# A decoder layer on one core: the loops over pairs of head groups and pairs of chunks, written out instead of looped

## The chip, the cores and the metric

The kernel runs on one core of one Trainium2 chip. The metric is the device time of one execution in microseconds (us). Its engines are TensorE (PE in the profile; PEld are its weight loads), VectorE (DVE), ScalarE (ACT), GpSimd (POOL) and SyncE (SP), which here only issues transfers.

## What is computed

Two sequences of 2048 rows with 512 features go through one decoder layer: causal self-attention with 16 heads of 32, cross-attention to 77 context rows, and a mixture of 8 experts of which each row takes 2, each with a residual and a layer norm:

```python
x = _layernorm(x + attn_ref(x, Wqkv, Wout, bout))             # causal, 16 heads
x = _layernorm(x + xattn_ref(x, ctx, ctx, mask, Wq, bq, ...)) # 77 context rows
x = _layernorm(x + ffn_ref(x, w1, b1, w2, b2, centroids, w_route))
...
logits = cos_scores + route_scores
gates = _top_k_softmax(logits, 2)
h = jax.nn.gelu(jnp.einsum('bsd,edh->bseh', x, w1) + b1, approximate=False)
expert_out = jnp.einsum('bseh,ehd->bsed', h, w2) + b2
out = jnp.einsum('bse,bsed->bsd', gates, expert_out)
```

## The kernel before, in words

It is written engine by engine: each engine has a program of its own, and semaphores order them. There are three blocks, one after the other.

`project` (to about 280 us) makes queries, keys and values and writes them to memory. It is straight code and the change doesn't touch it.

`self_attention` works on 8 *head groups* (2 sequences x 4 groups of 4 heads), numbered here from 0. The work of a group is cut into 160 *units* (a chunk of 512 queries, a tile of 128 keys, a head): TensorE makes scores (L865), ScalarE their exponentials (L762), TensorE the products with the values (L885). Beside them, for the group's next chunks, TensorE makes untransposed scores (L851) of which VectorE takes the row maxima (L804, L808). GpSimd adds the exponentials up (L637); TensorE turns the totals into softmax sums, ScalarE evicts those (L772, four times per group, once per chunk of queries), SyncE moves them (L698), VectorE inverts them (L822), GpSimd scales the output with them (L647), ScalarE makes its upper half (L777) and GpSimd the lower one (L652). Every engine runs the same function `step(i, s, ...)` over a common count of units `s`, so that the order of the work on each is fixed by hand. Two groups are a *lap*. `laps` (L506 and following) runs the first 52 units (`TAIL`) as straight code, then a loop of `LAPS - 1` = 3 turns of 320 units, and then the last lap as straight code with what remains. Each turn begins and ends at unit 52 of an even group: its first at group 0, the branch back at groups 2 and 4, the exit at group 6. From there group 6 and group 7 are straight code. In the last lap SyncE also issues the first rows for the second half (L941, L942).

`chains` does the rest for 8 *chunks* of 512 rows. A *slot* (`slot`) runs the chain of one chunk, from the output projection ("out") over cross-attention to the gates, and between its stages the expert units of the chunk before, which fill TensorE (L1429 makes nearly all products of both; `fps` are those of the experts, `cps` those of the chain). `run` does one slot as straight code, then a loop of `LOOPED` = 3 turns with two slots each, then the last two slots as straight code (the last without a chain). SyncE has its own loop (L1115) of the same three turns. The branches back lie behind the second slot of the first and second turn. The stages that the prediction speaks of: "out" (its first product, into `cps` from `wout_p_hi`), "turn1" (the rows are transposed, L1452, and cut into an upper part by ScalarE, L1177, and a lower by VectorE, L1236), "query" (L1429 from `wq_p_hi`), "out2" (the second output projection, 48 products in a row), and the gates' transposes (L1498). The bias rows are added by GpSimd (L1129), and VectorE cuts the hidden units (L1380).

In a loop, a wait is made against a value that depends on the turn. `Count.at` gives it:

```python
    def at(self, lap, k):

        return (lap + 1) * self.per + k + 1
```

With `lap` the loop's register this is worked out by a register instruction ahead of the wait; with `lap` a number it is a constant. The same holds for addresses such as `bass.ds(b * T + c * CH, CH)` in the transfers.

Of the kernel before, what the change touches and what calls it, by code (L numbers as in the profile page):

```python
# [57 lines left out]
def start_stored(sp, *rings):  # L58

    for ring in rings:
        for s in ring:
            sp.sem_inc(s, 1)

def stored_at(n):

    return 16 * n + 1
# [333 lines left out]
def self_attention(nc, S, x_rows, q_parts, k_parts, v_rows, o_parts, inv_rows):  # L402
# [11 lines left out]
    LAPS = GROUPS // 2  # L414
# [38 lines left out]
    def schedule():  # L453
# [18 lines left out]
        def done(u, lead):  # L472
            t = spent[u % NVU] + lead + (u // NVU) * ends[-1]
            laps, rest = divmod(t, ends[-1])
            return int(laps) * NAUX + sum(e <= rest + 1e-9 for e in ends)
# [30 lines left out]
    def laps(engine, step):  # L506

        for s in range(TAIL):  # L510
            step(0, s, 0, None)
        with engine.Fori(0, LAPS - 1) as i:
            for s in range(TAIL, TAIL + 2 * NVU):
                step(i, s, None, None)
        for s in range(TAIL, TAIL + 2 * NVU):
            step(LAPS - 1, s, None, 2 * NVU)
# [26 lines left out]
    with ExitStack() as stack:  # L543
# [52 lines left out]
        def _(pool):  # L596
# [25 lines left out]
            def step(i, s, first, end):  # L622
# [27 lines left out]
                if c is not None:  # L650
                    pool.wait_ge(o_hi_done.sem, o_hi_done.at(i, c))
                    nc.gpsimd.tensor_tensor(o_out[:, c % 2, 1], o_sb[:], o_out[:, c % 2, 0],  # L652
                                            ALU.subtract).then_inc(split_done.sem, 1)

            laps(pool, step)

        @block.sync
# [280 lines left out]
def load_rows(sp, S, x_rows, o_parts, n):  # L938

    rows = bass.ds(n * CH, CH)  # L940
    sp.dma_start(S["x1"][:], x_rows[rows, :].rearrange("(j p) d -> p j d", p=P)).then_inc(S["x_loaded"], 16)  # L941
    sp.dma_start(S["oT"][:], o_parts[:, :, rows].rearrange("s (t p) n -> p s t n", p=P)).then_inc(S["oT_loaded"], 16)  # L942

def chains(nc, W, S, weights, x_rows, o_parts, mask, k_blocks, v_ctx, out):
# [26 lines left out]
    for e in range(E + 1):  # L972
        UNITS += [("hidden", e, n) for n in range(2) if e < E]
        UNITS += [("bias", 0, j) for j in range(TT) if e == 1] + [("expert", e - 1, j) for j in range(TT) if e > 0]
    NUNIT = len(UNITS)
    F_USES = ["act" if kind == "hidden" else "dve" for kind, _, _ in UNITS]
    assert 2 * NUSE % CB == 0 and 2 * NUNIT % FB == 0

# [6 lines left out]
    LOOPED = (NC - 2) // 2  # L985
# [10 lines left out]
    def nth(uses, k):  # L996

        return uses[:k].count(uses[k])

    with ExitStack() as stack:  # L1000
# [47 lines left out]
        def at(c, i, u, k):  # L1048

            return c.at(i, u * (c.per // 2) + k)  # L1050

        def chunk(i, u):
            return 2 * i + u + 1
# [18 lines left out]
        def run(engine, slot, weights_used=False):  # L1072
            slot(-1, 1, with_experts=False)
            if weights_used:
                engine.wait_ge(w_loaded, 16 * len(weights))
            with engine.Fori(0, LOOPED) as i:
                slot(i, 0)
                slot(i, 1)
            slot(LOOPED, 0)
            slot(LOOPED, 1, with_chain=False)  # L1080
# [7 lines left out]
        @block.sync  # L1088
        def _(sp):
            def load_context(n):  # L1090

                b = n // CPB
                sp.dma_start(keys[:].rearrange("p g n -> p (g n)"), k_blocks[bass.ds(b, 1)].rearrange(
                    "b p n -> (b p) n")).then_inc(kv_loaded, 16)
                sp.dma_start(vals[:], v_ctx[bass.ds(b, 1)].rearrange("b p n -> (b p) n")).then_inc(kv_loaded, 16)
                sp.dma_start(mask_sb[:], mask[bass.ds(b, 1)].rearrange("b a c s -> (b a c s)").partition_broadcast(
                    P)).then_inc(kv_loaded, 16)

            def load_next(i, u):

                sp.wait_ge(dve_read.sem, at(dve_read, i, u, nth(USES, AT_O + TT - 1)))
                load_rows(sp, S, x_rows, o_parts, chunk(i, u) + 1)
                load_context(chunk(i, u) + 1)

            def store(i, u):
                sp.wait_ge(normed3.sem, at(normed3, i, u, TT - 1))
                sp.dma_start(out[bass.ds((chunk(i, u) - 1) * CH, CH), :].rearrange("(j p) d -> p j d", p=P),
                             x2[u][:]).then_inc(stored[u], 16)

            start_stored(sp, stored)  # L1110
            load_context(0)
            for dst, src in weights:
                sp.dma_start(dst, src).then_inc(w_loaded, 16)
            load_next(-1, 1)
            with sp.Fori(0, LOOPED) as i:  # L1115
                for u in range(2):
                    load_next(i, u)
                    store(i, u)
            store(LOOPED, 0)
            store(LOOPED, 1)  # L1120
            for s in stored:
                sp.wait_ge(s, stored_at(NC // 2))

        @block.gpsimd
        def _(pool):
# [31 lines left out]
            def finish(i, u):  # L1157
                pool.wait_ge(varied3.sem, at(varied3, i, u, 0))
                root(rstd3[:], rooted3, TT)

            run(pool, program(chain, finish=finish))

        @block.scalar
        def _(act):
# [46 lines left out]
            def experts(i, u, f, kind, e, j):  # L1211
                if kind == "hidden":
# [4 lines left out]
                                         bias=W["b1_sb"][:, n:n + 1], scale=UN).then_inc(gelu_done.sem, 1)  # L1217

            run(act, program(chain, experts))

        @block.vector
        def _(dve):
# [15 lines left out]
            def spreads(rows, st, ag, rs, c, i, u, which, source, k0):  # L1238

                c_sum, c_spread, c_var, _, _ = c  # L1240

                for j in range(TT):
                    if j > 0:
                        dve.wait_ge(c_sum.sem, at(c_sum, i, u, which * TT + j - 1))
                    dve.wait_ge(source.sem, at(source, i, u, k0 + j))
                    nc.vector.bn_stats(st[:, j], rows[:, j]).then_inc(c_sum.sem, 1)  # L1246
                    if j > 0:
                        nc.vector.bn_aggr(ag[:, j - 1], st[:, j - 1]).then_inc(c_spread.sem, 1)
                dve.wait_ge(c_sum.sem, at(c_sum, i, u, which * TT + TT - 1))
                dve.wait_ge(c_spread.sem, at(c_spread, i, u, which * TT + TT - 2))  # L1250
                nc.vector.tensor_scalar(rs[:, 0:TT - 1], ag[:, 0:TT - 1, 1], EPS, None, ALU.add)
                nc.vector.bn_aggr(ag[:, TT - 1], st[:, TT - 1]).then_inc(c_spread.sem, 1)
                dve.wait_ge(c_spread.sem, at(c_spread, i, u, which * TT + TT - 1))
                nc.vector.tensor_scalar(rs[:, TT - 1:TT], ag[:, TT - 1:TT, 1], EPS, None,  # L1254
                                        ALU.add).then_inc(c_var.sem, 1)
# [142 lines left out]

            gated.lead(dve, made=1)
            run(dve, program(chain, experts, finish))  # L1400

        @block.tensor
# [201 lines left out]
```

## Time and profile before

| | us |
|---|---|
| runs of the kernel, median of 3 | 2635.22 |
| lowest and highest | 2634.8, 2636.45 |
| profiled execution, span from its first to its last instruction | 2629.2 |

The profile is of one execution, of which only the span is given; it leaves out what lies around the first and last instruction. Of the span TensorE is busy for 2430.0 us, VectorE for 1715.9, GpSimd for 1119.8 and ScalarE for 1097.3. Attention runs from about 280 to 1360 us, the second half from there to the end. A row of a timeline gives the start in us, the duration, engine, line, operation, what it writes and reads, the shape and how many there are; in brackets is the idle time of the engine ahead of it and who released it. "issue" stands where nothing that the profile shows released it. Records of sequencers have a q behind the engine's name and no data; the name PEldq is that of TensorE's sequencer.

### The profile page before, as it was taken

To read this page: it belongs to the slowest core of one execution; us is meant where nothing else is said; L and a number is where in the kernel's file an instruction comes from. 1 tells how busy PE (TensorE), PEld (TensorE's weight loads), DVE (VectorE), ACT (ScalarE), POOL (GpSimd) and SP (SyncE) were. 2 spreads that over 40 slices of the span, in tenths; PEclk is the share of its full clock that TensorE was granted. 3 is DMA by queue.
4 is the path that set the end of the run, shared out by engine and by line. 5 is a ranking of instruction groups with operands and counts; after the bars stand their busy time and mean duration, and the time that the engine had idled before them with its cause. 6 is when DMAs were issued, how large, how long until landed. Compare 5 with 4: busy or idle time off the path is not lost. (4 is left out here: it accounts for less than half of the span.)

```text
span 2629.2 us, 42902 instructions
## 1 busy us (share of the span) xinstructions
PE 2430.0 (92%) x13556; PEld 1018.3 (39%) x13556; DVE 1715.9 (65%) x3957; ACT 1097.3 (42%) x2066; POOL 1119.8 (43%) x404
## 2 busy tenths in 40 slices
PE   8999799999999999999956799999999999999998
PEld 3444223332333233323213354444445454454543
DVE  4443687776777677767405477767677776767665
ACT  4331256665666566666623242332324232322420
POOL 0000379988898989898952111102111111101100
PEclk9999799999999999999977899999999999999999
DMA  7864312212121212140021101010100101010000
GB/s 250 294 212 156 89 38 54 58 42 59 42 58 42 63 38 76 28 111 20 25 93 60 45 1 62 1 46 18 41 22 1 63 1 46 17 45 17 1 17 17
DMA packets 130506, 155.66 MB, mean 59 GB/s; under 512 B 19838, under 2 KB 98174, under 8 KB 129245
## 3 DMA queue, kind: packets, MB, share of 16 engines
q1 hardware_dynamic: 130269, 152.69, 18.9%
q8 instruction: 126, 2.06, 0.3%
q14 instruction: 111, 0.91, 0.1%
HBM read 99.96 MB, written 52.17 MB: 58 GB/s over the span
## 5 line engine op out<-in xcount | busy, mean ns | idle before, releaser
L762 ACT ACTIVATE probs<-st_ps 128x512 f32<-128x512 f32 (+3 forms) x1280 | 605.3, 536 | 359.0 <-PE st_ps L865 206.6
L637 POOL TENSOR_TENSOR total<-total,probs 128x2048 f32<-128x2048 f32 (+3 forms) x200 | 706.3, 3531 | 77.8 <-ACT probs L762 65.6
L804 DVE TENSOR_REDUCE seg_max<-s_ps 128x1 f32<-128x512 f32 x768 | 506.2, 684 | 143.4 <-PE s_ps L851 139.9
L865 PE MATMUL st_ps<-q_pair,k_pair 98*128 98x512 f16 (+3 forms) x1280 | 445.5, 362 | 36.6 <-ACT probs L762 22.7
L851 PE MATMUL s_ps<-k_pair,q_pair 96*128 96x512 f16 (+3 forms) x1280 | 446.0, 363 | 31.9 <-DMA q_pair<-q_parts 11.2
L1429 PE MATMUL fps<-x2T,w_p_hi 128*128 128x512 f16 x1024 | 317.3, 379 | 0.0
L885 PE MATMUL o_ps<-probs,v_sb 128*32 128x512 f32 (+3 forms) x2560 | 309.0, 556 | 0.0
L808 DVE CUSTOM_DVE_ANT_0 s_ps<-s_ps,later 128x384 f32<-128x384 f32 (+3 forms) x512 | 250.4, 497 | 89.1 <-issue 85.9
L1429 PE MATMUL fps<-w_p_hi,hT 128*128 128x512 f16 x1024 | 306.1, 381 | 0.0
L865 PEld LDWEIGHTS st_ps<-q_pair,k_pair 98*128 98x128 f16 x1280 | 124.8, 99 | 357.7 <-ACT probs L762 264.7
L1133 POOL TENSOR_TENSOR rstd<-rstd,keep_power 128x4 f32<-128x4 f32 x24 | 26.1, 1090 | 552.0 <-DVE rstd L1254 552.0
L1148 POOL TENSOR_TENSOR soft<-soft,ssum 128x1232 f32<-128x1232 f32 x32 | 72.9, 2287 | 384.4 <-DVE ssum L1284 384.4
L851 PEld LDWEIGHTS s_ps<-k_pair,q_pair 96*128 96x128 f16 x1280 | 126.9, 100 | 227.3 <-DVE seg_max L804 111.4
L1216 ACT ACTIVATE hidden<-fps,keep_b_sb 128x512 f32<-128x512 f32 x128 | 86.4, 686 | 303.7 <-PE fps L1429 303.4
L1391 DVE SCALAR_TENSOR_TENSOR x<-fps,gates_un,x 128x512 f32<-128x512 f32 x256 | 183.9, 745 | 36.2 <-PE fps L1429 33.8
L1429 PE MATMUL fps<-w_p_lo,hT 128*128 128x512 f16 x512 | 194.6, 380 | 0.0
L1429 PE MATMUL fps<-x2T,w_p_lo 128*128 128x512 f16 x512 | 194.0, 379 | 0.0
L637 POOL TENSOR_TENSOR total<-probs 128x2048 f32<-128x2048 f32 (+1 forms) x32 | 136.4, 4263 | 52.8 <-ACT probs L762 52.8
L1380 DVE TENSOR_SCALAR hT<-hidden 128x512 f16<-128x512 f32 x128 | 86.0, 672 | 107.6 <-ACT hidden L1216 107.0
L1429 PEld LDWEIGHTS fps<-x2T,w_p_hi 128*128 128x128 f16 x1024 | 100.2, 98 | 128.8 <-DVE x L1391 5.9
L1429 PEld LDWEIGHTS fps<-w_p_hi,hT 128*128 128x128 f16 x1024 | 98.1, 98 | 131.0 <-issue 20.8
L1187 ACT ACTIVATE soft<-soft 128x1232 f32<-128x1232 f32 x32 | 39.4, 1231 | 200.4 <-DVE soft L1277 200.4
(164 smaller groups left out, 3403.8 us busy)
## 6 DMA issues: line engine op xcount, KB each, us to landing
k_pair<-k_parts SPq DMA_DIRECT2D x96, 128.0 KB, 3.6
q_pair<-q_parts SPq DMA_DIRECT2D x96, 128.0 KB, 4.7
x_raw<-xT_in SPq DMA_DIRECT2D x8, 1024.0 KB, 6.3
q_parts<-qk_out SPq DMA_DIRECT2D x32, 256.0 KB, 3.6
k_parts<-qk_out SPq DMA_DIRECT2D x32, 256.0 KB, 3.9
piece_raw<-w_in SPq DMA_DIRECT2D x8, 1024.0 KB, 8.7
v_rows<-v_out SPq DMA_DIRECT2D x32, 256.0 KB, 2.2
w_parts<-piece_cut SPq DMA_DIRECT2D x8, 1024.0 KB, 5.6
```

Of the source, the lines that this page charges most:

```text
L637: last = nc.gpsimd.tensor_tensor(summed[:, :, off:], other[:, :, off:], probs[:, k % NP, :, off:], ALU.add)
L762: nc.scalar.activation(probs[:, k % NP, h, off:], st_ps[:, p % (2 * NVU) % RING, off:], ACT.Exp, scale=SCALE).then_inc(exp_done.sem, 1)
L804: nc.vector.reduce_max(highest, s_ps[:, slot], AX.X).then_inc(s_read.sem, 1)
L808: nc.vector.tensor_tensor_reduce(s_ps[:, slot, 0:width], s_ps[:, slot, 0:width], later[:, CH - width:CH], 1.0, MASKED, ALU.add, ALU.max, h ...
L851: nc.tensor.matmul(s_ps[:, slot, 0:width], q_pair[a][0:NR, c, h, j * P:(j + 1) * P], k_pair[a][0:NR, h, s * CH:s * CH + width], start=True ...
L865: last = nc.tensor.matmul(st_ps[:, slot, off:], k_pair[a][:, h, kt * P:(kt + 1) * P], q_pair[a][:, c, h, off:], start=True, stop=not diagonal)
L885: last = nc.tensor.matmul(o_ps[out, off:], v_sb[a][:, kt, out], probs[:, k % NP, h, off:], start=(kt == 0), stop=final)
L1148: nc.gpsimd.tensor_tensor(soft[:, j], soft[:, j], ssum[:, j, :].rearrange("p (h a) -> p h a", a=1).broadcast_to([P, H, S2]), ALU.mult).the ...
L1216: nc.scalar.activation(hidden[:, n % 2], fps[:, (u * NUNIT + f) % FB], ACT.Gelu, bias=W["b1_sb"][:, n:n + 1], scale=UN).then_inc(gelu_done ...
L1380: nc.vector.tensor_scalar(hT[:, 0, e % 2, j], hidden[:, n % 2], XS, None, ALU.mult).then_inc(h_hi.sem, 1)
L1391: nc.vector.scalar_tensor_tensor(x2[q][:, j], bank, gates_un[q][:, j, e:e + 1], x2[q][:, j], ALU.mult, ALU.add).then_inc(added.sem, 1)
L1429: last = nc.tensor.matmul(bank, lhs(a, t), rhs(b, t), start=(n == 0), stop=(n == len(steps) - 1))
```

## The change

In three places a hardware loop of the engine becomes a Python loop, so its body is written out once per turn, with `i` a number.

```diff
@@ laps, in self_attention
         for s in range(TAIL):
             step(0, s, 0, None)
-        with engine.Fori(0, LAPS - 1) as i:
+        for i in range(LAPS - 1):
             for s in range(TAIL, TAIL + 2 * NVU):
                 step(i, s, None, None)
@@ run, in chains
-            with engine.Fori(0, LOOPED) as i:
+            for i in range(LOOPED):
                 slot(i, 0)
                 slot(i, 1)
@@ SyncE's program, in chains
-            with sp.Fori(0, LOOPED) as i:
+            for i in range(LOOPED):
                 for u in range(2):
                     load_next(i, u)
                     store(i, u)
```

TensorE's program, as it stands in memory, grows from 5492 rows to 7864, VectorE's from 2411 to 3034; ScalarE's shrinks in rows, from 1311 to 662, since instructions that a register instruction stood between now stand together. TensorE's program before has 902 register instructions, VectorE's 648 and ScalarE's 615; after there are none.

TensorE at the end of the attention loop's body, before (`s_ps` are the scores for the maxima, `st_ps` those for the exponentials, `o_ps` the output):

```order
L863 REGISTER_ALU
L865 MATMUL st_ps<-q_pair,k_pair 128x512
L839 REGISTER_ALU
L851 MATMUL s_ps<-k_pair,q_pair 128x512
L885 MATMUL o_ps<-probs,v_sb 32x128 x4
L512 REGISTER_ALU
L512 COMPARE_AND_BRANCH
L865 MATMUL st_ps<-q_pair,k_pair 128x512
L851 MATMUL s_ps<-k_pair,q_pair 128x256
```

The rows behind the branch are those of the last lap. The same place of the changed program, at unit 52 of group 2:

```order
L865 MATMUL st_ps<-q_pair,k_pair 128x512
L851 MATMUL s_ps<-k_pair,q_pair 128x512
L885 MATMUL o_ps<-probs,v_sb 32x128 x4
L865 MATMUL st_ps<-q_pair,k_pair 128x512
L851 MATMUL s_ps<-k_pair,q_pair 128x256
L865 MATMUL st_ps<-q_pair,k_pair 128x512
```

The branch and the register instructions are gone, and the matrix products keep their order.

TensorE at the end of the second half's loop body, before (`fps` are the experts, `cps` the chain):

```order
L1429 MATMUL fps<-w_p_hi,hT 128x512 x2
L1429 MATMUL fps<-w_p_lo,hT 128x512
L1495 REGISTER_ALU
L1415 REGISTER_ALU
L1498 MATMUL cps<-keep_ident,gates 8x128 x4
L1076 REGISTER_ALU
L1076 COMPARE_AND_BRANCH
L1429 MATMUL cps<-wout_p_hi,keep_oT 128x512 x2
```

And the same place in the changed program, between the second and the third slot of what was the loop:

```order
L1429 MATMUL fps<-w_p_hi,hT 128x512 x2
L1429 MATMUL fps<-w_p_lo,hT 128x512
L1498 MATMUL cps<-keep_ident,gates 8x128 x4
L1429 MATMUL cps<-wout_p_hi,keep_oT 128x512 x2
L1429 MATMUL cps<-wout_p_lo,keep_oT 128x512
```

The gates' transposes are followed directly by the next slot's output projection.

## Rows read from the trace of the kernel before

**Rows 1.** The page, part 1: busy us, share of the span, instructions

```profile
PE 2430.0 (92%) x13556; PEld 1018.3 (39%) x13556; DVE 1715.9 (65%) x3957; ACT 1097.3 (42%) x2066; POOL 1119.8 (43%) x404
```

**Rows 2.** Records of line L512: duration ns min/median/max, first to last start us

```profile
L512 PEldq COMPARE_BRANCH  x3: 76/3302/3522, 612.4 to 1123.2; - x3
```

**Rows 3.** Records of line L1076, the same columns

```profile
L1076 PEldq COMPARE_BRANCH  x3: 83/3525/3780, 1773.2 to 2377.6; - x3
```

**Rows 4.** Timeline of TensorE behind the first branch back of each loop

```profile
615.91 0.61 PE L865 MATMUL st_ps<-q_pair,k_pair 98*128 98x512 f16 x1 [2.85 <-issue]
...
1777.31 1.03 PE L1429 MATMUL cps<-wout_p_hi,keep_oT 128*128 128x512 f16 x2 [3.59 <-issue]
```

**Rows 5.** Stretch behind the branch: length, busy us by engine, PEclk, DMA share, GB/s

```profile
615.90:620.90 5.00, 4.99 (x16) 1.31 (x16) 2.56 (x6) 2.66 (x5) 4.84 (x5) 0.50 0.19 60
```

**Rows 6.** Waits of the attention stretch: waiter, who released it, us in total, times, longest

```profile
PE st_ps L865 <- issue: 9.5, 3, 3.6
```

**Rows 7.** Timeline of ScalarE: evictions of the softmax sums, some of the 32

```profile
459.13 0.59 ACT L772 ACTIVATE den<-den_ps 128x512 f32<-128x512 f32 x1
...
586.43 0.59 ACT L772 ACTIVATE den<-den_ps 128x512 f32<-128x512 f32 x1
...
597.50 0.59 ACT L772 ACTIVATE den<-den_ps 128x512 f32<-128x512 f32 x1
...
626.18 0.59 ACT L772 ACTIVATE den<-den_ps 128x512 f32<-128x512 f32 x1
...
717.02 0.59 ACT L772 ACTIVATE den<-den_ps 128x512 f32<-128x512 f32 x1
...
842.99 0.59 ACT L772 ACTIVATE den<-den_ps 128x512 f32<-128x512 f32 x1
...
972.68 0.59 ACT L772 ACTIVATE den<-den_ps 128x512 f32<-128x512 f32 x1
...
983.74 0.59 ACT L772 ACTIVATE den<-den_ps 128x512 f32<-128x512 f32 x1
...
1006.87 0.59 ACT L772 ACTIVATE den<-den_ps 128x512 f32<-128x512 f32 x1
...
1097.14 0.59 ACT L772 ACTIVATE den<-den_ps 128x512 f32<-128x512 f32 x1
...
1227.39 0.59 ACT L772 ACTIVATE den<-den_ps 128x512 f32<-128x512 f32 x1
```

**Rows 8.** Timeline of ScalarE: the wait for the scaled output in groups 1 and 2

```profile
522.32 0.63 ACT L777 ACTIVATE o_out<-o_sb 128x512 f16<-128x512 f32 x1 [3.51 <-POOL o_sb L647]
...
654.16 0.63 ACT L777 ACTIVATE o_out<-o_sb 128x512 f16<-128x512 f32 x1 [2.95 <-POOL o_sb L647]
```

**Rows 9.** Timeline of VectorE in group 6

```profile
1143.91 0.25 DVE L822 RECIPROCAL inv_small<-inv_small 128x16 f32<-128x16 f32 x1 [4.52 <-DMA inv_small<-den]
```

**Rows 10.** Chain of waits in order of time: start, us; "out2" of each slot

```profile
1582.48 10.36 PE cps L1429 x48
...
1734.74 10.36 PE cps L1429 x48
...
1886.01 10.36 PE cps L1429 x48
...
2036.71 10.36 PE cps L1429 x48
...
2187.02 10.36 PE cps L1429 x48
...
2339.09 10.36 PE cps L1429 x48
...
2490.02 10.36 PE cps L1429 x48
```

**Rows 11.** Timeline of TensorE in the last slot with a chain, first product of "query"

```profile
2406.22 0.61 PE L1429 MATMUL cps<-work,wq_p_hi 128*128 128x512 f16 x1 [3.70 <-DVE work L1236]
```

**Rows 12.** Timeline of VectorE before "query", second slot of the first turn

```profile
1642.04 4.75 DVE L1380 TENSOR_SCALAR hT<-hidden 128x512 f16<-128x512 f32 x1
```

## The prediction

> **What bounds the kernel now.** I read the page first: TensorE is busy for 92% of the span [rows 1], so only what leaves it idle, or at the lower clock, can be won back. Then I asked for everything recorded at the two loop lines. At the attention loop TensorE's sequencer has three compare-and-branch records, with a shortest, median and longest of 76, 3302 and 3522 ns [rows 2]; at the loop of the second half they are 83, 3525 and 3780 ns [rows 3]. Each loop has three turns, so two branches of each are taken and the third falls through: a taken branch holds TensorE's sequencer for 3.3 to 3.8 us, one that falls through for 0.08 us. The timeline of TensorE shows what that does to the engine: 2.85 us of idle before the first scores behind the branch and 3.59 us before the first output projection, both released by "issue", that is by nothing the profile shows [rows 4]. [...]
>
> So there are four taken back edges, two per loop, and the question is what each costs the program, not the engine.
>
> **The change part by part.** *The arithmetic of wait values.* Inside the loops nearly every wait of the five engines is preceded by a register instruction that works out its value; they all go, some 900 rows of TensorE's program among them. In the list of waits of the attention stretch, TensorE's idle time before scores that is released by "issue" is 9.5 us in only 3 pieces, the longest 3.6 [rows 6]. Three pieces cannot be hundreds of register instructions; one of them is the 2.85 us of rows 4. I take 0 for this part: the work that hides it is the running matmul or activation of each engine. In the second half the same holds by the slots worked out below, of which one has constants and is no quicker than the best with registers.
>
> *The two back edges of attention.* They lie at unit 52 of a head group's 160, in groups 2 and 4 (counted from 0). ScalarE's eviction of the softmax sums at the end of a group stands at the same place in each group, so its starts give the length of a group [rows 7]. Groups without an edge: 586.43 - 459.13 = 127.30, 842.99 - 717.02 = 125.97, 1097.14 - 972.68 = 124.46, mean 125.91. Groups with one: 717.02 - 586.43 = 130.59 and 972.68 - 842.99 = 129.69, mean 130.14. The difference is 4.23 us each, 8.5 us for two. From above it is bounded by what the edge costs at its own place: the stretch from the first to the second eviction takes 626.18 - 597.50 = 28.68 us in group 2 and 1006.87 - 983.74 = 23.13 us in group 5, so 5.55 us each, 11.1 us for two. From below by the quicker group with an edge against the slowest without, 129.69 - 127.30 = 2.39, 4.8 us for two. I take 8.5, since it is the mean over five groups.
>
> Why less than 5.55 stays: GpSimd sums the probabilities and scales the output, and ScalarE stands still until the scaled output is there: 3.51 us in group 1, but 2.95 us in group 2 [rows 8]. TensorE's pause at the edge lets GpSimd catch up by 0.56 us. When the edge goes, this wait grows to the 3.5 us of the others; the 4.23 has that in it.
>
> *The two back edges of the second half.* One slot (a chunk's chain beside the experts of the chunk before) repeats, and the chain of waits has its second output projection in each [rows 10]. The differences are 152.26, 151.27, 150.70, 150.31, 152.07 and 150.93 us. The second and the fourth hold the taken edges (TensorE paused at 1777.31 [rows 4], and one period later); the last holds none and runs behind the loop, with constants. Mean with an edge 150.79, without 151.49. So slots with an edge are **no longer**, in spite of the 3.59 us. The reason is in the other slots: there TensorE waits 3.70 us for VectorE's low part of the turned rows before the query projection [rows 11], because VectorE is late; one cut of the hidden units takes 4.75 us there [rows 12], while GpSimd adds a bias row. A slot with an edge has no such wait: the pause at the edge comes first, VectorE catches up in it, and has made its cut before GpSimd's add. Without the edge the wait for VectorE comes in its place. So each edge removed costs 151.49 - 150.79 = 0.70 us, +1.4 us for two. Bounds from the extremes of the slots: a gain of 151.27 - 150.70 = 0.57 each (-1.1 us), or a loss of 152.26 - 150.31 = 1.95 each (+3.9 us).
>
> A rule on the branch itself: the rows give a taken branch 3302 to 3780 ns [rows 2, 3]. [...]
>
> *The other engines.* Their branches go as well. SyncE and GpSimd come to the edge behind TensorE, so I cost theirs at nothing: TensorE's pause covers them, and it goes together with them. What ScalarE and VectorE lose there is inside the differences above, which are taken between whole groups and slots.
>
> **Sum.** 2629.2 (span of the profiled execution) - 8.5 + 1.4 = 2622.1 us. The median of the runs is 2635.22, that is 6.0 us more than this span; I carry the 6.0 over: **2628.1 us**, 0.27% less. By the bounds: 2629.2 - 11.1 - 1.1 + 6.0 = 2623.0 and 2629.2 - 4.8 + 3.9 + 6.0 = 2634.3. A measurement of this kernel can tell about 0.2%, 5.3 us, from no change, so "faster" begins below 2629.9.
>
> **Rivals.**
> *The second half pays too.* TensorE's pause there (3.59 us) and the time at half clock behind it (5 us at about half, some 2.5 us, as in rows 5) would come back, 6.0 us per edge. For it: TensorE is the engine that ends the span. Against it: the six slots. With one edge paid 2629.2 - 8.5 - 6.0 + 0.7 + 6.0 = 2621.4, with both 2614.7.
>
> *Attention gives all of it back.* If GpSimd is the bound over a whole group, the wait of rows 8 grows by the entire pause, and the group keeps its length; only the +1.4 remains: 2636.6, no change. For it: group 6, of which the greater part is already straight code, takes 1227.39 - 1097.14 = 130.25 us [rows 7], as long as one with an edge. Against it: group 6 has a wait of its own, 4.52 us of VectorE for the small transfer of the sums [rows 9], at the place where SyncE also issues the first rows for the second half; and the odd groups are shorter with the same work for GpSimd.
>
> *The branch is not the cost.* If the 3.3 us are a wait that happens to be booked on the branch, only 4 x 0.08 us go: 2634.9, no change. For it only that the profile names no releaser. Against it: all four taken ones have it, and neither that falls through. [...]
>
> *Straight code is slower.* The programs of the engines are longer now. If bringing the straight code in makes TensorE wait, a wait would cost what a taken branch costs there, 3.3 us and some 2.5 us at the lower clock, 5.8 us. From three such waits the kernel is slower by over 0.2%: 2628.1 + 17.4 = 2645.5. For it: the first piece of rows 6 is not at an edge, and its releaser isn't shown. Against it: the last lap and the last slot are straight code already, and only that one wait of such a length outside the edges is on record. [...]
>
> That the change does nothing is excluded: no branch of either loop and no register instruction is left in the programs of TensorE, VectorE and ScalarE.
>
> **How the numbers follow.** Forecast 0.66; second half pays 0.10; attention gives back 0.12; branch not the cost 0.05; straight code slower 0.07. The forecast's own range is 2623.0 to 2634.3, of which four fifths lie below 2629.9. Faster: 0.66 x 0.8 + 0.10 = 0.63. Within 0.2%: 0.13 + 0.12 + 0.05 = 0.30. Slower: 0.07. The range leaves out the slower case and the full payment in the second half, and reaches from one edge paid, 2621.4, to attention giving back, 2636.6.
>
> **What would show it.** In the profile of the changed kernel: no branch records at the loop lines; groups 2 and 4 of attention at 124 to 127 us, with no "issue" wait of TensorE near unit 52; ScalarE's wait for the scaled output at 3.5 us in groups 2 and 4 too; group 6 still near 130 us. In the second half all six slots at 150.7 to 152.3 us, and a wait of about 3.7 us of TensorE for VectorE before the query in all of them. I am wrong if the slots fall to 145 us (second half pays), if groups 2 and 4 stay at 130 us, or if new "issue" waits of 3 us appear in the straight code.

## Result and profile after

| | median us (runs) | ratio to before, 95% interval | span of the profiled execution |
|---|---|---|---|
| before, beside the first runs | 2635.14 (4) | | 2629.2 |
| changed | 2618.65 (4) | 0.9934 [0.992, 0.9948] | 2617.6 |
| before, in the repetition | 2634.43 (22) | | |
| changed, in the repetition (change_again) | 2620.83 (4) | 0.9939 [0.9922, 0.9955] | 2619.8 |

The change makes the kernel faster by 16.5 us, and by 13.6 us in the repetition. The forecast was 7.1 us, so the gain is 1.9 to 2.3 times as large, and the time lies below the range given.

The page of the changed kernel, its head, the first rows of part 1 and the instruction queues of part 3:

```profile
span 2617.6 us, 36273 instructions
...
PE 2421.4 (93%) x13556; PEld 1013.8 (39%) x13556; DVE 1718.9 (66%) x3957; ACT 1102.5 (42%) x2066; POOL 1118.5 (43%) x404
...
q8 instruction: 108, 1.77, 0.3%
q14 instruction: 66, 0.54, 0.1%
```

The work is the same, with the instruction counts of [rows 1]. The two queues that bring instructions move 1.77 + 0.54 = 2.31 MB now, where they moved 2.06 + 0.91 = 2.97 MB before: the programs are longer as they stand in memory, but fewer instructions are run, 36273 where there were 42902. The register instructions are not all of it: the kernel one_turn below, which keeps them and takes no branch back, moves 1.93 + 0.78 = 2.71 MB. At the two loop lines nothing is recorded any more.

The timeline of ScalarE, evictions of the softmax sums at the ends of groups, which answer to [rows 7], with the second and third eviction of group 2 and then the waits for the scaled output of groups 1 and 2, which answer to [rows 8]:

```profile
457.38 0.59 ACT L772 ACTIVATE den<-den_ps 128x512 f32<-128x512 f32 x1
...
584.32 0.59 ACT L772 ACTIVATE den<-den_ps 128x512 f32<-128x512 f32 x1
...
595.16 0.59 ACT L772 ACTIVATE den<-den_ps 128x512 f32<-128x512 f32 x1
...
618.05 0.59 ACT L772 ACTIVATE den<-den_ps 128x512 f32<-128x512 f32 x1
...
711.01 0.59 ACT L772 ACTIVATE den<-den_ps 128x512 f32<-128x512 f32 x1
...
520.70 0.63 ACT L777 ACTIVATE o_out<-o_sb 128x512 f16<-128x512 f32 x1 [4.34 <-POOL o_sb L647]
...
647.67 0.63 ACT L777 ACTIVATE o_out<-o_sb 128x512 f16<-128x512 f32 x1 [4.64 <-POOL o_sb L647]
```

Group 1 takes 584.32 - 457.38 = 126.94 us, and group 2, which had an edge, 711.01 - 584.32 = 126.69 us, where it took 130.59. The stretch between the first and the second eviction of group 2 takes 618.05 - 595.16 = 22.89 us, where it took 28.68 with the edge. The wait for GpSimd is 4.34 and 4.64 us, more than in [rows 8].

The chain of waits of the changed kernel, "out2" of the seven slots that have both a chain and experts, as in [rows 10], and behind the first its query projection (start, us):

```profile
1577.41 10.36 PE cps L1429 x48
...
1644.17 12.10 PE cps L1429 x48
1727.58 10.36 PE cps L1429 x48
...
1877.75 10.36 PE cps L1429 x48
...
2027.94 10.36 PE cps L1429 x48
...
2178.12 10.36 PE cps L1429 x48
...
2328.30 10.36 PE cps L1429 x48
...
2478.49 10.36 PE cps L1429 x48
```

The six differences are 150.17, 150.17, 150.19, 150.18, 150.18 and 150.19 us. Before they lay between 150.31 and 152.26, and their sum was 907.54; now it is 901.08. So the second half is quicker by 6.5 us where I forecast that it loses 1.4. They lie just below the 150.7 to 152.3 us that I gave. The wait ahead of the query is in all six, as forecast. The list of waits in the second half (in total, times, longest), and the first product of one query in TensorE's timeline:

```profile
PE cps L1429 <- DVE work L1236: 21.4, 6, 3.6
```

```profile
1644.17 0.61 PE L1429 MATMUL cps<-work,wq_p_hi 128*128 128x512 f16 x1 [3.57 <-DVE work L1236]
```

Six slots, six waits of 3.6 us, and still each slot is quicker than any of those before. That left two questions: whether the gain of attention is the edges or the register instructions, and where the second half's 6.5 us come from.

### The profile page after: what moved, and what is told of

Its sections match the earlier page's. It is cut to its first block and busy times, and to the rows that moved or that the text cites. A ratio compares the mean times of both kernels' runs of the same rounds, so it can differ in the third digit from the quotient of the medians.

```text
span 2617.6 us, 36273 instructions
## 1 busy us (share of the span) xinstructions
PE 2421.4 (93%) x13556; PEld 1013.8 (39%) x13556; DVE 1718.9 (66%) x3957; ACT 1102.5 (42%) x2066; POOL 1118.5 (43%) x404
## 3 DMA queue, kind: packets, MB, share of 16 engines
q8 instruction: 108, 1.77, 0.3%
## 5 line engine op out<-in xcount | busy, mean ns | idle before, releaser
L1380 DVE TENSOR_SCALAR hT<-hidden 128x512 f16<-128x512 f32 x128 | 92.1, 719 | 105.7 <-ACT hidden L1216 105.0
```

The costliest lines, as they stand in the source:

```text
L1380: nc.vector.tensor_scalar(hT[:, 0, e % 2, j], hidden[:, n % 2], XS, None, ALU.mult).then_inc(h_hi.sem, 1)
```

## Experiments

Two measures stand beside the total in all of them, since the total carries a scatter of some us. *Attention* is the time from the first to the last of the 32 evictions of the sums; *six slots* is the time from the first to the last "out2". Before they are 1347.8 - 335.2 = 1012.6 and 907.54 us, after 1340.2 - 334.4 = 1005.8 and 901.08 us.

| kernel | median us (runs) | ratio, 95% interval | attention | six slots |
|---|---|---|---|---|
| one_turn | 2627.96 (10) | 0.9975 [0.9966, 0.9985] | 1006.7 | 908.08 |
| hint_back | 2627.45 (7) | 0.9973 [0.9961, 0.9984] | 1008.3 | 907.99 |
| attn_only | 2626.64 (8) | 0.9972 [0.9961, 0.9982] | 1005.5 | 907.53 |
| half_only | 2627.63 (10) | 0.9974 [0.9965, 0.9984] | 1015.3 | 901.17 |
| dve_half | 2629.01 (7) | 0.9972 [0.9961, 0.9984] | 1014.0 | 901.10 |
| pe_half | 2635.22 (10) | 1.0003 [0.9994, 1.0013] | 1013.3 | 907.92 |
| rest_half | 2634.01 (10) | 0.9994 [0.9984, 1.0003] | 1013.7 | 907.54 |
| change_again | 2620.83 (4) | 0.9939 [0.9922, 0.9955] | 1005.9 | 901.06 |
| bias_query | 2586.55 (4) | 0.9814 [0.9798, 0.9831] | 1007.2 | 869.80 |
| bias_scores | 2596.37 (4) | 0.9854 [0.9838, 0.987] | 1005.8 | 876.80 |

The kernel before took 2634.47 us beside the first four, 2634.43 beside the next four, and 2635.23 beside the last two. Attention and six slots are read from one profiled execution of each kernel. Kernels whose attention is the same differ in it by up to 2.7 us, kernels whose second half is the same differ in the six slots by 0.2 us at most.

### one_turn: the edges alone go

```diff
-        with engine.Fori(0, LAPS - 1) as i:
-            for s in range(TAIL, TAIL + 2 * NVU):
-                step(i, s, None, None)
+        if engine.engine == nc.sync.engine:
+            ...
+        else:
+            for turn in range(LAPS - 1):
+                with engine.Fori(turn, turn + 2, 2) as i:
+                    for s in range(TAIL, TAIL + 2 * NVU):
+                        step(i, s, None, None)
...
-            with engine.Fori(0, LOOPED) as i:
-                slot(i, 0)
-                slot(i, 1)
+            for turn in range(LOOPED):
+                with engine.Fori(turn, turn + 2, 2) as i:
+                    slot(i, 0)
+                    slot(i, 1)
```

Each body stands three times in the program, in a loop of one turn, so that the branch falls through while `i` stays a register and the waits keep their register instructions. SyncE alone is written out with numbers, here and in the second half.

> The bodies are written out as in the change, but each turn keeps a loop of its own that falls through, so TensorE, VectorE, ScalarE and GpSimd keep their register instructions (TensorE 2706, as many as the kernel before executes) and no branch back is taken. SyncE is written out with constants. Theory 'only the edges count, register arithmetic is free': 2618.7 us, the time of the change. Theory 'edges and registers': the profile of the change has every group of attention 0.5 us shorter by its 88th exponential (64.0 us against 64.5) and every slot of the second half shorter by some 0.8 us beyond what the clock accounts for, so 6 groups x 0.5 + 6 slots x 0.8 = 8 us at most stay: 2622 to 2627 us. Rival 'the clock's timing alone made the rest': anything from 2616 to 2624, with the six slots unequal in length again.

The loop line's records and the sums' evictions of this kernel (ns min/median/max, first to last start):

```profile
L1083 PEldq COMPARE_BRANCH  x3: 78/78/78, 1768.2 to 2373.5; - x3
L778 ACT ACTIVATE den<-den_ps x32: 592/592/597, 335.8 to 1342.5; 128x512 f32<-128x512 f32 x32
```

No branch of either loop goes back; TensorE's in the second half, shown here, take 78 ns each. The median, 2627.96 us, lies above all that was expected (2618.7, 2622 to 2627, or 2616 to 2624): the theory with registers had the sign right and the size too small. Attention is 1342.5 - 335.8 = 1006.7 us, nearly all of the change's gain there. The six slots take 908.08 us, 0.5 more than before the change: without a single taken edge the second half wins nothing. Its gain must come from taking away what this kernel keeps.

### hint_back: the same loops, with a hint instruction at the head of each body

```diff
-        with engine.Fori(0, LAPS - 1) as i:
+        with nc.Fori(0, LAPS - 1, engines=bass.OrderedEngineSet([engine.engine]), hint_back_edge=True) as i:
...
-            with engine.Fori(0, LOOPED) as i:
+            with nc.Fori(0, LOOPED, engines=bass.OrderedEngineSet([engine.engine]), hint_back_edge=True) as i:
...
-            with sp.Fori(0, LOOPED) as i:
+            with nc.Fori(0, LOOPED, engines=bass.OrderedEngineSet([sp.engine]), hint_back_edge=True) as i:
```

```profile
L512 PEldq COMPARE_BRANCH  x3: 80/356/388, 616.3 to 1119.8; - x3
L1076 PEldq COMPARE_BRANCH  x3: 88/453/472, 1773.6 to 2378.9; - x3
```

### attn_only and half_only: one half of the change each

attn_only has the first piece of the change's diff alone, half_only the other two.

```diff
@@ attn_only
-        with engine.Fori(0, LAPS - 1) as i:
+        for i in range(LAPS - 1):
@@ half_only
-            with engine.Fori(0, LOOPED) as i:
+            for i in range(LOOPED):
...
-            with sp.Fori(0, LOOPED) as i:
+            for i in range(LOOPED):
```

> Only the attention loop is written out; the second half keeps its loops. The forecast's own term: attention 8.5 us shorter, 2635.1 - 8.5 = 2626.6 us. By the stages of the change's profile (start of attention's exponentials to its last eviction 1036.7 us against 1043.1): 6.4 us, 2628.7 us. If the 4.2 us by which the change also shrank outside the span (2619.38 - 2617.6 = 1.8 us against 2635.2 - 2629.2 = 6.0 us) belong to the attention loop: 2624 us.

> Only the loops of the second half are written out. The forecast's own term: 1.4 us slower, 2636.5 us, with every slot near 151.5 us. Theory 'registers and the clock': all six slots at 150.2 us as in the change's profile, 6.5 us less, with up to 2.7 us given back or not in the slot ahead of them by the clock: 2629 to 2632 us. If the 4.2 us outside the span belong to these loops: 2625 to 2628 us.

Each wins in its own half and not in the other: 1005.5 and 907.53, against 1015.3 and 901.17. In the medians they win 7.8 and 6.8 us; together 14.7, beside the 13.6 and 16.5 measured for the whole change. The two halves add up. The forecast's own term held for attn_only (2626.6 expected, 2626.64 measured) and fell for half_only (2636.5 expected, 2627.63 measured), whose slots are at 150.2 us as in the changed kernel.

### dve_half, pe_half, rest_half: the second half by engine

Only the named engine's program of the second half is written out: VectorE's, TensorE's, or those of ScalarE, GpSimd and SyncE. This is dve_half; pe_half has TensorE in the condition, and rest_half has ScalarE and GpSimd, with SyncE's loop written out as in the change.

```diff
-            with engine.Fori(0, LOOPED) as i:
-                slot(i, 0)
-                slot(i, 1)
+            if engine.engine == nc.vector.engine:
+                for i in range(LOOPED):
+                    slot(i, 0)
+                    slot(i, 1)
+            else:
+                with engine.Fori(0, LOOPED) as i:
+                    slot(i, 0)
+                    slot(i, 1)
```

> Only VectorE's loop of the second half is written out; TensorE, ScalarE, GpSimd and SyncE keep theirs, and attention is as before. Theory 'the 1.1 us per slot come through VectorE, whose statistics of a row tile wait on one another, each with a register instruction between': slots without TensorE's branch fall from 150.7-152.3 us to 150.2-150.7, those with it are as long or shorter, six slots together 901 to 904 us, whole 2628 to 2631 us. Rival 'TensorE's own register instructions': six slots stay at 907.5 us, 2635 us.

> Only TensorE's loop of the second half is written out. This takes away both of its branches back there and its register instructions, nothing else. Theory 'VectorE's registers': as in the kernel with registers and no branches (908.1 us for the six slots), 907 to 909 us, whole 2634 to 2636 us. Rival 'TensorE's registers': 901 us, 2628 us.

> ScalarE's, GpSimd's and SyncE's loops of the second half are written out, TensorE and VectorE keep theirs. Theory 'VectorE's registers': no change, six slots at 906 to 908 us, 2634 to 2636 us. Rival 'they share it' (norm's root on GpSimd, upper halves on ScalarE): 903 to 905 us, 2631 us.

> The changed kernel once more, on the same chip as the three beside it. The sum of the parts: attention 8 us (attn_only) and slots 6.5 us (half_only) under the kernel before, 2634.5 - 14.5 = 2620 us; six slots at 901 us again if their length is the program's and not luck.

All four came out where the first theory had them. VectorE alone gives all of it: 901.10 us, where the others give 907.92 and 907.54. TensorE's and ScalarE's branches in dve_half, and then its first and last "out2" in the chain of waits:

```profile
L1081 PEldq COMPARE_BRANCH  x3: 76/3705/3760, 1775.6 to 2376.6; - x3
L1081 ACTq COMPARE_BRANCH  x3: 40/45/45, 1776.2 to 2377.1; - x3
```

```profile
1587.08 10.36 PE cps L1434 x48
...
2488.18 10.36 PE cps L1434 x48
```

TensorE's sequencer is still held for 3.7 us at each of the two edges, and the six slots together are as quick as in the changed kernel. Since one_turn has no edge on VectorE and is not quicker, it is VectorE's register instructions that cost the 6.5 us.

How they do it is to be read in VectorE's timeline, in a layer norm of the first turn (two of the four steps). Before:

```profile
1634.04 1.49 DVE L1246 BATCH_NORM_STATS2 stats<-keep_x 128x6 f32<-128x512 f32 x2
...
1635.65 0.69 DVE L1246 BATCH_NORM_STATS2 stats<-keep_x 128x6 f32<-128x512 f32 x1
1636.26 0.17 DVE L1248 BATCH_NORM_AGGREGATE agg<-stats 128x2 f32<-128x6 f32 x1
1636.47 0.69 DVE L1246 BATCH_NORM_STATS2 stats<-keep_x 128x6 f32<-128x512 f32 x1
...
1637.64 0.15 DVE L1254 TENSOR_SCALAR rstd<-agg 128x1 f32<-128x1 f32 x1
```

After:

```profile
1628.62 1.41 DVE L1246 BATCH_NORM_STATS2 stats<-keep_x 128x6 f32<-128x512 f32 x2
...
1630.06 0.69 DVE L1246 BATCH_NORM_STATS2 stats<-keep_x 128x6 f32<-128x512 f32 x1
1630.67 0.17 DVE L1248 BATCH_NORM_AGGREGATE agg<-stats 128x2 f32<-128x6 f32 x1
1630.79 0.69 DVE L1246 BATCH_NORM_STATS2 stats<-keep_x 128x6 f32<-128x512 f32 x1
...
1631.95 0.15 DVE L1254 TENSOR_SCALAR rstd<-agg 128x1 f32<-128x1 f32 x1
```

The instructions are equally long, but a step takes 1636.47 - 1635.65 = 0.82 us before and 1630.79 - 1630.06 = 0.73 after. Ahead of each statistics instruction the code waits twice, at L1244 for the step before and then at L1245 for the row, and each wait's value is worked out by a register instruction. The records of both lines before the change, in the stretch 1634.5 to 1637.2 us:

```profile
L1244 DVEq ALU_OP  x2: 40/40/40, 1634.9 to 1635.7; - x2
L1245 DVEq ALU_OP  x3: 40/40/40, 1634.8 to 1636.4; - x3
```

That of L1244 is at 1635.7, beside the statistics instruction that runs since 1635.65, and costs nothing. That of L1245 stands in the program behind the wait of L1244, so it comes only when the step before is done, at 1636.4, and the next statistics instruction starts behind it, at 1636.47. A constant needs nothing there: after the change the next start overlaps the aggregate by 0.05 us (1630.67 + 0.17 against 1630.79), where before it is 0.04 behind it. The timeline marks no wait at it. In one_turn, which keeps the register instructions and takes no edge, a step is as long as before (1631.30 - 1630.49 = 0.81 us).

From its first row to the end of its last the norm takes 1637.79 - 1634.04 = 3.75 us before and 1632.10 - 1628.62 = 3.48 after, 0.27 less. Two such norms stand in VectorE's row between the gates and the query (before at 1620.75 and 1634.04), so some 0.5 us per slot are read from these rows. The part on the register arithmetic below comes to 0.77; the rest of it I don't assign.

### bias_query and bias_scores: GpSimd's add elsewhere

The six slots kept a wait of 3.6 us of TensorE before the query, behind a cut of VectorE that takes 4.73 us in the changed kernel beside an add of GpSimd. These two start from the changed kernel and move that add to where VectorE should make no cuts that TensorE waits for. It has to be done only before the rows are read again behind cross-attention.

```diff
@@ bias_query
-                elif stage == "turn1":
-                    pool.wait_ge(c_ready.sem, at(c_ready, i, u, AT_T1 + TT - 1))
+                elif stage == "query":
+                    pool.wait_ge(c_ready.sem, at(c_ready, i, u, AT_Q))
                     add_row(W["bo_bc"], biased)
@@ bias_scores
-                elif stage == "turn1":
-                    pool.wait_ge(c_ready.sem, at(c_ready, i, u, AT_T1 + TT - 1))
-                    add_row(W["bo_bc"], biased)
                 elif stage.startswith("scores"):
                     at_end = int(stage[-1])
+                    if at_end == 1:
+                        pool.wait_ge(c_ready.sem, at(c_ready, i, u, AT_S + NG - 1))
+                        add_row(W["bo_bc"], biased)
```

> The changed kernel, with GpSimd's add of the second bias row moved from 'turn1' to 'query': it waits for the first query product, not for the last transposes. In the change's profile this add (4.5 us) runs beside one cut of the hidden units, which then takes 4.73 us on VectorE instead of 0.43, and TensorE waits 3.57 us for what follows it; behind the first query product VectorE is idle for 11 us. Theory 'the wait before the query is this collision': the cut falls to 0.43 us, the 3.57 us go, and so does the time at the lower clock behind them (query 11.73 us against 10.16), 5.1 us in each of seven slots with experts: 2620.8 - 36 = 2585 us. Rival 'VectorE is late anyway': the wait shrinks by under 1 us and the time stays above 2612 us.

> The same add, moved on to the second score stage. There VectorE works on the softmax beside it. Theory as above: also free of the wait before the query, so about 2585 us, or up to 4 us per slot slower than that (2585 to 2613 us) where the add now meets a cut that TensorE waits for. Rival: above 2612 us.

The cut and the add in the changed kernel, timelines of VectorE and GpSimd:

```profile
1636.26 4.73 DVE L1380 TENSOR_SCALAR hT<-hidden 128x512 f16<-128x512 f32 x1
```

```profile
1636.19 4.52 POOL L1129 TENSOR_TENSOR keep_x<-keep_x,keep_bo_bc 128x2048 f32<-128x2048 f32 x1 [2.85 <-PE cps L1452]
```

The add begins 0.07 us before the cut and ends at 1640.71, the cut at 1640.99. The cut is over 0.28 us after the add. It is not always the cut that is long: in dve_half's first slot the add begins at 1645.93 us and the cut at 1645.94, the cut takes 0.42 us, and the VectorE instruction behind it, which begins at 1646.39, takes 4.88 us where it otherwise takes 0.69. The same two places in bias_query:

```profile
1636.19 0.42 DVE L1380 TENSOR_SCALAR hT<-hidden 128x512 f16<-128x512 f32 x1
```

```profile
1643.31 4.52 POOL L1129 TENSOR_TENSOR keep_x<-keep_x,keep_bo_bc 128x2048 f32<-128x2048 f32 x1 [10.05 <-PE cps L1429]
```

And its chain of waits, "out2" and query of the first slot, the next "out2" and the last:

```profile
1577.33 10.36 PE cps L1429 x48
...
1640.53 10.47 PE cps L1429 x48
1722.30 10.36 PE cps L1429 x48
...
2447.13 10.36 PE cps L1429 x48
```

The cut takes 0.42 us, the wait before the query is gone, and the query takes 10.47 us where it took 12.10: the granted clock is 1.00 over all of it, where in the changed kernel it was 0.58 over the query's first 3.8 us, behind the wait, and 1.00 over the rest. A slot takes 869.80 / 6 = 144.97 us where it took 150.18. Of these 5.2 us the wait is 3.6, and the query's time at the lower clock 12.10 - 10.47 = 1.6. This kernel beats both: 48.7 us below the one before, 34.3 below the 2620.83 of the changed kernel, and 1.6 from the 2585 expected.

bias_scores has the same quick cut and no such wait, but its slots take 876.80 / 6 = 146.13 us, 1.16 more than in bias_query. Its timelines of GpSimd, VectorE and TensorE, and then VectorE's same instruction in bias_query:

```profile
1655.37 4.52 POOL L1129 TENSOR_TENSOR keep_x<-keep_x,keep_bo_bc 128x2048 f32<-128x2048 f32 x1 [21.14 <-PE cps L1467]
1657.31 3.88 DVE L1277 TENSOR_TENSOR soft<-soft,smax 128x1232 f32<-128x1232 f32 x1
1669.88 0.60 PE L1429 MATMUL fps<-w_p_hi,hT 128*128 128x512 f16 x2 [1.00 <-DVE x L1391]
```

```profile
1656.34 1.44 DVE L1277 TENSOR_TENSOR soft<-soft,smax 128x1232 f32<-128x1232 f32 x1
```

There the add meets the softmax's subtraction, which takes 3.88 us where it takes 1.44, and later TensorE waits 1.00 us for VectorE, once in each slot; bias_query has no such wait.

## Why the prediction was wrong, point by point

**The edges of attention: right.** Forecast -8.5 us, with all of attention's change in it. The five kernels with attention looped (before, half_only, dve_half, pe_half, rest_half) have 1012.6, 1015.3, 1014.0, 1013.3 and 1013.7, mean 1013.8; the five with it written out (changed kernel, attn_only, change_again, bias_query, bias_scores) 1005.8, 1005.5, 1005.9, 1007.2 and 1005.8, mean 1006.0. The difference is 7.7 us. With the edges alone gone it is 1013.8 - 1006.7 = 7.1, which leaves 0.6 for the register instructions, less than equal kernels differ by. Groups 2 and 4 fell within the 124 to 127 us forecast, and group 6 stayed near 130.

**GpSimd's wait: right in kind, short in size.** I had it grow to 3.5 us. It grew to 4.64 us in group 2, and to 4.34 in group 1, which never had an edge. In one_turn, which removes the edges alone, it is 3.90 us in group 2 and unchanged in group 1:

```profile
522.99 0.63 ACT L783 ACTIVATE o_out<-o_sb 128x512 f16<-128x512 f32 x1 [3.52 <-POOL o_sb L653]
```

So the growth in group 1 comes with the register instructions' going. That the other engines reach the wait earlier by it, and give back there what they win, since GpSimd, which ends it, is not quicker, would fit these numbers and was not tested by itself.

**The edges of the second half: the mechanism right, the size too large.** I had +1.4 us for removing them. pe_half, which removes TensorE's, has 907.92, one_turn 908.08 and hint_back 907.99; the kernels that keep them and VectorE's registers have 907.54 (before, rest_half) and 907.53 (attn_only): a loss of 0.4 to 0.5 us. "The second half pays too" fell: a pause of 3.3 to 3.6 us of the busiest engine is worth nothing where without it the same engine waits 3.7 us for another a little later.

**The register arithmetic: the step that failed.** "I take 0 for this part" was -6.4 us with the edges kept (dve_half against before) and -7.0 without them (the changed kernel against one_turn), all of it on VectorE in the second half. It rested on two readings, and both were bad. The first was the three pieces of TensorE's "issue" idle [rows 6]: it speaks of the engine that has matmuls queued ahead, and in attention. VectorE's layer norm statistics hang one on the other, with 0.69 us and 0.17 us each, and nothing hides the 0.09 us by which a step is longer there (0.82 against 0.73). What VectorE loses TensorE then waits for: in the first slot it stood still for 1.77 us before the gates' transposes, 0.23 before those of "turn1" and 3.69 before the query; now it is 1.60, nothing and 3.57, which is 0.52 us less. The second was the comparison of slots, "of which one has constants and is no quicker than the best with registers". The slots before differ by up to 2 us for another reason, the products at the lower clock. The chain of waits of the kernel before, the query of the first slot, "out" behind the first edge, the query of the third, "out" behind the second edge, and the queries of the fifth and the sixth:

```profile
1650.03 13.41 PE cps L1429 x48
...
1777.31 12.92 PE cps L1429 x48
...
1953.56 11.85 PE cps L1429 x48
...
2079.02 12.22 PE cps L1429 x48
...
2254.56 13.22 PE cps L1429 x48
...
2406.22 12.50 PE cps L1429 x48
```

The granted clock over these six was 0.78, 0.81, 0.89, 0.86, 0.79 and 0.84, in order. Where it was 1.00 the query takes 10.47 us (bias_query, and the two slots with an edge) and "out" 10.36 (bias_query, at 1616.15 us). With that excess taken off, the slots of 152.26, 150.70 and 152.07 us are all 149.32, and the last, of 150.93, is 148.90. The slot that was partly straight code was quicker by 0.42 us; six straight ones after the change are 150.18 - 1.63 = 148.55, 0.77 less. The sign was in the rows, under a spread more than four times its size.

The 0.77 us are not won six times, though. The two slots with an edge come to 151.27 - 2.56 = 148.71 and 150.31 - 1.86 = 148.45 us, so they lost next to nothing by the registers. Summed over the six slots, the excess at the lower clock was 13.5 us before and is 6 x 1.63 = 9.8 now. Of the 6.5 us some 3.7 are less time at the lower clock, and 2.7 are the rest. Both go when VectorE's loop alone is written out (dve_half). Why the waits of 3.7 us before the query were followed by 1.38 to 2.94 us of such excess, and those of 3.57 us now by 1.63 each time, no run here shows.

**The rivals.** "The branch is not the cost" fell by one_turn, which has attention at 1006.7 us with no branch back taken, where it is 1012.6 before, and by hint_back, whose taken branches take 356 to 472 ns on TensorE. Its branches that fall through take 67 to 90 ns (both ends in one_turn). "Straight code is slower" fell: no wait of 3 us without a releaser is new, and the one that remains at the start of attention (3.37 us, at 302.80 us) was there before, with 3.6 us.

**The sum.** -7.7 and -6.5 are -14.2, between the two measurements of -13.6 and -16.5 for the whole. What is over lies outside the two measures: the stretch from the end of attention to the first "out2", which holds the first half slot of the loop too, lasts from 234.7 us (before) to 238.0 (bias_scores), and 237.2 in the changed kernel. I don't assign it further. Nor were the 6.0 us "around the span" what they seemed: in the executions of the kernel before of which both numbers are known they differ by 1.8 us, so the profiled execution of before, with its span of 2629.2, was one of its quicker ones. Forecast and median carried the same 6.0, so the difference was not touched.
